# The mixer's per-head root mean square: in 64 rows and spread by matmuls, with the gate products ahead of the scan

### Which function is being tuned?

```python
proj = x @ in_proj_w.T                                # x: 4096 tokens of 256 on each core
q, k, v, a, g = split(proj, 5)                        # 16 heads of 16 channels each
q = q * rsqrt(mean(q * q, axis=head) + eps)           # one number per head and token
k = tanh(k)
a = clip(sigmoid(a + 2.0), 0.6, 0.9995)
u = k * v
# in chunks of 64 tokens: prefix = cumprod(a); states = prefix * (state + cumsum(u / max(prefix, 1e-6)))
gate = sigmoid(g)
y = gate * (q * states) + (1.0 - gate) * v
x = x + RES * (y @ out_proj_w.T)
x = x + RES * (silu(rms(x) @ fc_w.T) @ proj_w.T)
```

### Which lines change?

The block matrix becomes a [128, 2, 32] one that sums each head into one row. The squares of a segment go through eight float32 matmuls with 128 moving columns, each into its own 32 rows of a 128x128 PSUM tile (16 of every 32 rows are in use: 64 rows), and they are issued within the input projection, after its fifth tile. ScalarE takes the root of this small tile there, and VectorE, behind the prefix scan, its reciprocal, scaled and split into two float16 parts. Sixteen float16 matmuls with one-hot matrices (spread) write the reciprocals back to all channel rows in two places of psR, which VectorE reads in its product and thereby frees. The gate is applied ahead: (g - 1) * v and q * g are formed before the product with the state, and mixed is acc * r - (g - 1) * v. The one-hot matrices are made on GpSimd at the stage's start. The table of ring places is now a list, so that the places freed by VectorE and by ScalarE are told apart.

```diff
@@ -1522,7 +1522,12 @@
         n1, n2 = c.sb("n1", [P, DH]), c.sb("n2", [P, DH])
         scale1 = c.sb("scale1", [P, NT])
         t1, t2, t3 = c.sb("t1", [P, NT]), c.sb("t2", [P, NT]), c.sb("t3", [P, NT])
-        heads = c.sb("heads", [P, P])
+        HG = P // GT
+        RS = 16.0
+        heads = c.sb("heads", [P, DH, HG])
+        spread = c.sb("spread", [P, GT, DH, P], F16)
+        rs, ri = c.sb("rs", [P, P]), c.sb("ri", [P, P])
+        rip = c.sb("rip", [P, 2, P], F16)
         goes_on = c.sb("goes_on", [P, NS])
         two_bias, q_eps, r_eps = c.sb("two_bias", [P, 1]), c.sb("q_eps", [P, 1]), c.sb("r_eps", [P, 1])
         y = c.sb("y", [P, GT, D])
@@ -1532,7 +1537,7 @@
         five = c.sb("five", [P, PARTS, DH, SEG])
 
         FIVE = (five, odd[:].rearrange("p (f h n) -> p f h n", f=PARTS, h=DH))
-        qq, rq = seg("qq"), seg("rq")
+        qq = seg("qq")
         first, prefix, ratio, acc, mixed = (seg(n) for n in ("first", "prefix", "ratio", "acc", "mixed"))
         state = c.sb("state", [P, DH])
         x1 = c.sb("x1", [P, GT, D])
@@ -1569,16 +1575,26 @@
 
             return sum(uses(e) for e in range(-2, n))
 
-
-        def proj_base(n):
-            return before(n, lambda e: TILES_P * runs(e + 1) + MF * runs(e - 1) + DH * runs(e))
-
-        def rms_base(n):
-            return proj_base(n) + TILES_P * runs(n + 1)
-
-        def fc_base(n):
-            return rms_base(n) + DH * runs(n)
-
+        RMS_AT = 4
+        ring = []
+        for e in range(-2, NS + 2):
+            for m in range(TILES_P):
+                ring += [("proj", e, m)] if runs(e + 1) else []
+                ring += [("rms", e, 0)] if runs(e) and m == RMS_AT else []
+            ring += [("wide", e, hh) for hh in range(DH) if runs(e)]
+            ring += [("fc", e, m) for m in range(MF) if runs(e - 1)]
+        ring_of = {u: i for i, u in enumerate(ring)}
+
+        def fills(u):
+
+            return ring_of[u] + 1
+
+        def copies(u):
+
+            return sum(e[0] != "wide" for e in ring[:ring_of[u] + 1])
+
+        def place(u):
+            return ring_of[u] % PR
 
         def turns_h1(n):
             return before(n, lambda e: 2 * runs(e - 1) + 2 * runs(e + 2))
@@ -1609,14 +1625,23 @@
                 pool.memset(r_eps[:], 1e-6)
 
                 pool.wait_ge(consts, 2)
-                hv = heads[:].rearrange("p (h d) -> p h d", d=HD)
-                pool.affine_select(out=hv, in_=hv, compare_op=ALU.is_ge, fill=0.0, base=0,
-                                   pattern=[[-HD, P // HD], [0, HD]], channel_multiplier=1).then_inc(consts, 1)
+                pool.affine_select(out=heads[:], in_=heads[:], compare_op=ALU.is_ge, fill=0.0, base=0,
+                                   pattern=[[P, DH], [-HD, HG]], channel_multiplier=1).then_inc(consts, 1)
                 pool.memset(goes_on[:].rearrange("p (b s) -> p b s", s=SEQ // SEG)[:, :, 0:1], 0.0)
 
                 pool.wait_ge(consts, 3)
-                pool.affine_select(out=hv, in_=hv, compare_op=ALU.is_ge, fill=0.0, base=HD - 1,
-                                   pattern=[[HD, P // HD], [0, HD]], channel_multiplier=-1).then_inc(consts, 1)
+                pool.affine_select(out=heads[:], in_=heads[:], compare_op=ALU.is_ge, fill=0.0, base=HD - 1,
+                                   pattern=[[-P, DH], [HD, HG]], channel_multiplier=-1).then_inc(consts, 1)
+
+                pool.memset(spread[:], 1 / RS).then_inc(spread_made, 1)
+                for j in range(GT):
+                    of = spread[:, j]
+                    pool.wait_ge(spread_made, 2 * j + 1)
+                    pool.affine_select(out=of, in_=of, compare_op=ALU.is_ge, fill=0.0, base=HD * HG * j,
+                                       pattern=[[P, DH], [1, P]], channel_multiplier=-HD).then_inc(spread_made, 1)
+                    pool.wait_ge(spread_made, 2 * j + 2)
+                    pool.affine_select(out=of, in_=of, compare_op=ALU.is_ge, fill=0.0, base=HD - 1 - HD * HG * j,
+                                       pattern=[[-P, DH], [-1, P]], channel_multiplier=HD).then_inc(spread_made, 1)
 
                 def low_turned(src, parts, base, done):
 
@@ -1655,6 +1680,40 @@
                             mm = pe.transpose(psT[:, (2 * hh + b) * P:(2 * hh + b + 1) * P],
                                               src[:, 2 * half + b, hh * P:(hh + 1) * P], ident[:])
                     mm.then_inc(turned, 1)
+
+                def free(u):
+
+                    i = ring_of[u]
+                    if i >= PR:
+                        last = ring[i - PR]
+                        if last[0] == "wide":
+                            pe.wait_ge(wide_used, DH * last[1] + last[2] + 1)
+                        else:
+                            pe.wait_ge(emptied, copies(last))
+
+                def squares(n):
+
+                    free(("rms", n, 0))
+                    pe.wait_ge(qq_ready, n + 1)
+                    for hh in range(DH):
+                        for j in range(GT):
+                            mm = pe.matmul(psR[HG * j:HG * (j + 1), place(("rms", n, 0)), 0:P], heads[:, hh, :],
+                                           qq[:, hh, j * P:(j + 1) * P], start=(hh == 0), stop=(hh == DH - 1),
+                                           tile_position=(0, HG * j))
+                    mm.then_inc(filled, 1)
+
+                def widen(n):
+
+                    pe.wait_ge(ri_ready, n + 1)
+                    if n == 0:
+                        pe.wait_ge(spread_made, 2 * GT + 1)
+                    for hh in range(DH):
+                        free(("wide", n, hh))
+                        for j in range(GT):
+                            for part in range(2):
+                                mm = pe.matmul(psR[:, place(("wide", n, hh)), j * P:(j + 1) * P], spread[:, j, hh, :],
+                                               rip[:, part, :], start=(part == 0), stop=(part == 1))
+                        mm.then_inc(filled, 1)
 
                 def mlp(n, tiles):
 
@@ -1691,30 +1750,29 @@
 
                         pe.wait_ge(h1_parts, 2 * (n + 2))
                         for m in range(TILES_P):
-                            at = proj_base(n) + m
-                            wait_count(pe, emptied, at - PR + 1)
+                            free(("proj", n, m))
                             for hh in range(DH):
                                 for e, (wpart, hpart) in enumerate(PASSES):
-                                    mm = pe.matmul(psR[:, at % PR, :], wip[:, wpart, hh, m * P:(m + 1) * P],
+                                    mm = pe.matmul(psR[:, place(("proj", n, m)), :], wip[:, wpart, hh, m * P:(m + 1) * P],
                                                    h1p[:, hpart, hh, :], start=(hh == 0 and e == 0),
                                                    stop=(hh == DH - 1 and e == 2))
                             mm.then_inc(filled, 1)
+                            if m == RMS_AT and runs(n):
+                                squares(n)
+                    elif runs(n):
+                        squares(n)
                     if runs(n + 2):
 
                         pe.wait_ge(y_ready, n + 3)
                         turn(y, turns_h1(n), 0)
-                    if runs(n):
-
-                        pe.wait_ge(qq_ready, n + 1)
-                        for hh in range(DH):
-                            at = rms_base(n) + hh
-                            wait_count(pe, emptied, at - PR + 1)
-                            pe.matmul(psR[:, at % PR, :], heads[:], qq[:, hh, :], start=True, stop=True
-                                      ).then_inc(filled, 1)
+                    if runs(n) and runs(n + 1):
+                        widen(n)
                     if runs(n + 2):
                         turn(y, turns_h1(n), 1)
 
                     mlp(n - 2, (0, 1))
+                    if runs(n) and not runs(n + 1):
+                        widen(n)
                     if runs(n - 1):
 
                         pe.wait_ge(h2_ready, n)
@@ -1729,11 +1787,10 @@
                         if n == 1:
                             pe.wait_ge(weights_ready, 3)
                         for m in range(MF):
-                            at = fc_base(n) + m
-                            wait_count(pe, emptied, at - PR + 1)
+                            free(("fc", n, m))
                             for hh in range(DH):
                                 for e, (wpart, hpart) in enumerate(PASSES):
-                                    mm = pe.matmul(psR[:, at % PR, :], wfp[:, wpart, hh, m * P:(m + 1) * P],
+                                    mm = pe.matmul(psR[:, place(("fc", n, m)), :], wfp[:, wpart, hh, m * P:(m + 1) * P],
                                                    h2p[:, hpart, hh, :], start=(hh == 0 and e == 0),
                                                    stop=(hh == DH - 1 and e == 2))
                             mm.then_inc(filled, 1)
@@ -1768,9 +1825,15 @@
```

(59 more changed lines are left out.)

### What does the profiler show before the change?

One profiled execution on the slowest core, in us unless ns is written; L12 is line 12 of the kernel. 1 busy time (PEld: TensorE's weight loads), 2 busy tenths in 40 slices (PEclk: granted clock), 3 DMA queues, 4 the chain that ended last, 5 costly groups with the idle time before them and its releaser, 6 DMA issues. The chain is left out here.

```text
span 2410.5 us, 76032 instructions; the slowest of 8 cores (2400.3 to 2410.5 us)
## 1 busy us (share of the span) xinstructions
PE 2144.0 (89%) x31094; PEld 1598.6 (66%) x31094; DVE 2029.8 (84%) x6565; ACT 1455.6 (60%) x2402; POOL 1286.9 (53%) x1349
## 2 busy tenths in 40 slices
PE   3379999999999999966999975699999989779997
PEld 3168888888888889933565653488888974342323
DVE  7799999999999999558889947999999847749864
ACT  3657777777777777544656534577777641026781
POOL 2487777777777777411434232887887820001110
PEclk7689999999999999987999997799999999978998
DMA  8411000000000000010000007000000000021100
GB/s 223 146 40 77 7 7 8 9 8 7 7 7 7 7 9 3 3 61 0 1 1 1 1 1 233 2 23 16 16 8 7 3 3 1 23 57 22 26 9 10
DMA packets 64882, 66.42 MB, mean 28 GB/s; under 512 B 36902, under 2 KB 57494, under 8 KB 63126
## 3 DMA queue, kind: packets, MB, share of 16 engines
q1 hardware_dynamic: 64022, 60.71, 8.5%
q10 hardware_dynamic: 512, 0.85, 0.1%
HBM read 43.57 MB, written 17.83 MB: 25 GB/s over the span
## 5 line engine op out<-in xcount | busy, mean ns | idle before, releaser
L609 POOL TENSOR_SCALAR peer0b_left<-peer0b_iota,peer0b_ixT 128x128 f16<-128x128 f16 x512 | 437.1, 871 | 58.1 <-PE peer0b_psA L737 58.1
L697 PE MATMUL peer0b_psO<-peer_yTp,peer_keyin 128*128 128x128 f16 x6144 | 388.8, 220 | 0.0
L717 PE MATMUL peer0b_psX<-peer_keyout,peer0b_GP 128*128 128x256 f16 x3072 | 376.7, 273 | 0.0
L697 PEld LDWEIGHTS peer0b_psO<-peer_yTp,peer_keyin 128*128 128x128 f16 x6144 | 356.9, 98 | 18.9
L717 PEld LDWEIGHTS peer0b_psX<-peer_keyout,peer0b_GP 128*128 128x128 f16 x3072 | 289.9, 98 | 29.0
L795 ACT ACTIVATE peer0b_psO<-peer0b_psO 128x512 f32<-128x512 f32 x256 | 149.0, 582 | 144.8 <-PE peer0b_psO L697 143.7
L609 POOL TENSOR_SCALAR peer1b_left<-peer1b_iota,peer1b_ixT 128x128 f16<-128x128 f16 x256 | 218.1, 870 | 27.3 <-PE peer1b_psA L737 27.3
L697 PE MATMUL peer1b_psO<-peer_yTp,peer_keyin 128*128 128x128 f16 x3072 | 195.7, 221 | 0.0
L717 PE MATMUL peer1b_psX<-peer_keyout,peer1b_GP 128*128 128x256 f16 x1536 | 188.1, 273 | 0.0
L697 PEld LDWEIGHTS peer1b_psO<-peer_yTp,peer_keyin 128*128 128x128 f16 x3072 | 179.8, 99 | 8.6
L2430 ACT ACTIVATE attb_pt<-attb_psE 128x512 f32<-128x512 f32 x256 | 132.5, 605 | 53.0 <-PE attb_psE L2376 52.5
(11 more groups left out here) (437 smaller groups left out, 4884.2 us busy)
## 6 DMA issues: line engine op xcount, KB each, us to landing
peer_yTp<-yT_scratch SPq DMA_DIRECT2D x48, 128.0 KB, 2.1
all_x<-in_x SPq DMA_DIRECT2D x4, 1024.0 KB, 14.3
peer0a_raw<-in_key_inT SPq DMA_DIRECT2D x16, 256.0 KB, 3.6
yT_scratch<-peer0a_yTh SPq DMA_DIRECT2D x16, 256.0 KB, 4.2
peer0b_raw_out<-in_key_out SPq DMA_DIRECT2D x16, 256.0 KB, 3.0
keys_scratch<-peer_keyin SPq DMA_DIRECT2D x2, 2048.0 KB, 8.0
keys_scratch<-peer_keyout SPq DMA_DIRECT2D x2, 2048.0 KB, 8.0
peer_keyin<-keys_scratch SPq DMA_DIRECT2D x2, 2048.0 KB, 14.7
```

The lines of the kernel that those rows point to most:

```text
L609: ins = pool.tensor_scalar(left[:, 1, n, :], iota128[:], ixT[:, v % 2, n:n + 1], None, ALU.is_equal)
L697: mm = pe.matmul(bank(t, g)[:, j * P:(j + 1) * P], keyin[:, kp, at:at + P], yTp[:, t % RT, yp, h, :], start=(j == 0 and h == 0 and n == 0) ...
L717: mm = pe.matmul(psX[:, t % 2, 0:D], GP[:, g % RING, gp, j * P:(j + 1) * P], keyout[:, kp, jj * D:(jj + 1) * D], start=(jj == 0 and n == 0 ...
```

### How long did it take before?

| what | value |
|---|---|
| median of three runs | 2414.49 us (2410.53 to 2498.37) |
| profiled execution, its own time | 2412.22 us |
| its span, slowest core (core 2) | 2410.5 us |
| busy share, whole span: PE, DVE, ACT, POOL | 89%, 84%, 60%, 53% |
| mixer, first input projection to last fc tile | 1051 to 1425 us |
| start of the mixed write of segments 0, 1, 6 and 7 | 1101.0, 1139.5, 1352.3, 1391.9 us |
| from 1092 to 1133 us: PE, DVE, ACT busy; granted clock | 23.85, 37.28, 16.99 of 41 us; 0.76 |
| from 1214 to 1255 us: PE, DVE, ACT busy; granted clock | 39.37, 37.86, 24.55 of 41 us; 1.00 |

### What was predicted before the run?

TensorE was taken to set the pace in the mixer's middle. Six middle segments at 3.3 us each give +20 us, less 12 gained at the ends: +5 to +8 us, hence 2418 us, between 2404 and 2431.

### Did it help?

New time over old: 1.0214, so slower.

| | before | after |
|---|---|---|
| median of all runs | 2416.64 us (2410.53 to 2498.37, 4 runs) | 2486.52 us (2465.41 to 2587.24, 4 runs) |
| ratio after to before | | 1.0214, 95% interval 1.0162 to 1.0265 |
| profiled execution, span of its slowest core | 2412.22 us, 2410.5 us (core 2) | 2471.07 us, 2469.4 us (core 6) |
| mixer's output projection of segment 0 begins | 1102.3 us | 1099.8 us |
| the same of segment 7 | 1394.0 us | 1444.6 us |

The ratio leaves out runs that were disturbed on one die, so it is smaller than that of the medians. By it the change makes the kernel 2.1% slower, some 52 us, where 2418 us was forecast. The mixer shows most of it: from the output projection of segment 0 to that of segment 7 pass 344.8 us instead of 291.7, that is 53.1 of the 58.9 us between the two profiled spans.

A forecast was written before the change was run, and what follows sets the result against it.

The forecast's parts named there:

- TensorE sets the pace in the middle and VectorE's reciprocal lies in slack: Mixer's middle segments: TensorE is busy nearly all of 42.6 us; VectorE's 6.55 us reciprocal ends well before the output projection.
- Moving the squares into the projection costs 1.8 us: Middle segments: squares, formerly hidden behind ScalarE's work, lengthen the input projection by about 1.8 us; the pause behind it stays.
- overlapping column tiles: Squares in the input projection: the total of +5 to +8 us would be less if column tiles overlap; no size given.
- The wait for h2 is 1.5 us: Middle segments: later first residual and gate products ahead of the second norm make h2's turn wait about 1.5 us more.
- The sum: A middle segment grows by 1.8 + 1.5 = 3.3 us, perhaps 1 to 4; six of them give +20 us.
- 12 us come back at the ends: Mixer's ends: mixed values come about 9 us earlier at the first segment and some 3 us at the last.
- clearly slower case: Three-slot PSUM ring stalls input projection and fc stage 8 us in six segments: +48 us, 2463 us; over 2% slower 0.02.

### Why was the prediction wrong?

What was measured has a cause in two parts. First, in the changed kernel VectorE waits until the root of the squares is there (14.25 us idle in one middle segment) and then does 18 us of work, the two gate products included, before the second norm gives h2; TensorE, which sets the pace of the mixer, waits for h2 for 3.2 to 3.6 us in most full-clock segments, and the granted clock is half for the first matmuls behind such a wait. On a core that kept the full clock otherwise the kernel was 28.9 us longer (2435.2 against 2406.3 us), which alone is more than the forecast allowed. Second, the changed kernel met a granted clock of 0.81 on some pairs of cores: from about 1105 to 1265 us in the mixer, with a fall to 0.50 in between while TensorE waited, and on some of these again from about 1395 to 1495 us. In one execution the first stretch alone made a core 17.2 us longer (2452.4 us), and both made another 31.1 us longer (2466.3 us). With only the second norm moved ahead of the gate products the waits for h2 left the middle segments, no core of the profiled execution had the 0.81, and the ratio fell from 1.021 to 1.003 (0.9998 to 1.0057). Neither half of the change does this by itself: the kernel before with only the gate products moved measured 0.9991, and the changed kernel with the gates left at the end 1.0030. These three ran on another chip than the changed kernel when it was repeated, so they show what the order on VectorE costs, but not that it brings the 0.81.

Point by point:

- **TensorE sets the pace in the middle and VectorE's reciprocal lies in slack: right.** The reciprocal fell from 6.55 to 0.95 us in each of eight segments, and no middle segment became shorter.
- **Moving the squares into the projection costs 1.8 us: mis-sized.** Sixteen records over 32 output rows each took 0.65 us; over all 128 rows they took 1.95 us. That overlapping column tiles would make it less was named and not priced. The projection and its pause together grew by 0.7 us (from the start of the output projection to the second turn of y 21.03 us against 20.35).
- **The wait for h2 is 1.5 us: mis-sized.** The first residual was forecast to end about 5 us later and ended 3.9 us later (17.0 instead of 13.1 us after the start of the output projection); the two gate products (3.4 us together) then filled the 2.1 us that VectorE had waited there for the root of the norm, and went beyond it. So h2 came 5.7 us later (30.1 instead of 24.4 us after the same start). In the kernel before h2 had been ready 1.7 us ahead of its turn, and since the squares were short TensorE was only 0.7 us late. What was saved on the squares was waited at h2: 5.7 - 1.7 - 0.7 = 3.3 us, and 3.2 was measured in such a segment.
- **The sum left the clock behind a pause out: the step that failed in the middle.** 24 matmuls behind the wait take 4.03 instead of 2.78 us; from the turn of h2 to the fc stage it is 7.8 us instead of 6.1. In some segments the longer pause at the second turn of y (2.45 instead of 1.63 us) does the same: 48 matmuls take 7.07 instead of 5.40 us. On the core without the 0.81 a middle segment became (1342.6 - 1149.4) / 4 = 48.3 us against 42.6: 5.7 us more, where 3.3 was forecast. Behind a wait of 3.6 us for h2 the granted clock was 0.50 from 1291 to 1293 us and 1.00 from 1295 us on. The Trainium skill, TensorE: Matmul & The Clock Gate, Part 1, "What's actually happening", says that the half-rate clock is the array's default after idle time and that activity releases it. The trace agrees.
- **12 us come back at the ends: the step that failed there.** The first output projection began 2.5 us earlier, not 9: the squares of segment 0 wait in program order for the fifth tile of the next projection, so VectorE stood idle for 4.9 us and could not start its reciprocal before 1085.8 us, with 12.7 us of work still between that and the mixed values; and the mixer's first turn of y also began 2.4 us later. On the core without the 0.81 the last segment gained 1.2 us, not 3, and the interval before it grew by 7.7 us, with a wait for h2 of 5.5 us.
- **The granted clock was taken as given: the largest single miss on the slowest core.** The forecast's clearly slower case was the PSUM ring; TensorE's waits for ScalarE at the ring came to 0.5 us in all from 1095 to 1365 us. It had no case in which the full clock is not granted to a busy TensorE, and that cost up to 31.1 us.

What brings the 0.81 is open. It begins at 1104 to 1108 us, where the kernel with only the norm moved ahead has had the same program so far on every engine (the moved block first runs at 1124 us; its first output projection began at 1099.4 us, that of the hit cores at 1093.4 to 1100.0) and has 1.00. Two cores of the changed kernel itself, in the same execution as the hit ones, have 1.00 there too. So the program up to that point does not decide it. Matmuls in column tiles don't bring it: with three times as many, on the same chip, the clock of the mixer fell only to 0.50, behind waits. Nor does the wait for h2 alone, as the kernels with untiled and with tripled squares have that wait (up to 2.2 us in a middle segment) and not the 0.81 in the mixer. It isn't bound to the mixer either: with tripled squares two cores met it in the stage behind, from about 1575 to 1620 us. All four edits of the changed kernel avoided it in the mixer in their traces, three of them on another chip than the repeated unedited one, which was not tried there. Whether the edit or the chip kept it away is open for these three. The Trainium skill, TensorE: Matmul & The Clock Gate, Part 1, "Seeing it yourself", tells of a peak-current limiter that takes a whole die to 13/16 of the clock (0.81) once a third core of it runs dense matmuls, and holds it while the load lasts. The level agrees with the trace. The rest does not: in one execution cores 4 and 5 had 0.81 from 1190 to 1230 us and cores 6 and 7 of the same die 0.96 and 0.91, and in the kernel before all eight cores stood at 1.00 from 1150 to 1310 us with TensorE busy for 153 of the 160 us.

### What carries over to other kernels?

When an engine off the critical path is relieved, look at the order of what it does next, not at its busy time: here VectorE's busy time fell (from 36 to 28 of 40 us in a full-clock stretch) and the one result that TensorE needed came 5.7 us later, because a new early wait and two early products stood ahead of it in program order. Two changes that each cost next to nothing can cost together when both draw on the same slack, so measure them one by one and then together. Price each new pause of TensorE with the slower matmuls behind it: behind waits for h2 of 3.2 to 3.6 us in middle segments, 7.5 to 8.9 us passed from the turn of h2 to the fc stage instead of 6.1. And compare core by core within one execution: the cores that kept the full clock told the cost of the order apart from that of the clock.

### What did the runs show of the hardware?

- Eight float32 matmuls (16 records) with 128 columns took 0.65 us in four column tiles of 32 rows, 1.95 us over all 128 rows; the tripled set of 48 records took 1.52 us.
- A granted clock of 0.81 stood from 1144 to 1264 us and, on fewer cores, from 1396 to 1496 us, with lower values only around pauses of TensorE; some pairs of cores had it and others of the same die and execution did not. A kernel with 0.9 us more TensorE work per segment, which did not meet it in the mixer, was faster on the same chip than the one that did (1.0143 against 1.0203), so a slower granted clock can outweigh the work that is saved.
- VectorE's product of 1024 columns took 1.22 to 1.23 us in one place and 2.17 to 2.18 us in others, the same instruction. The product of q and g, which stood ahead of h2 in the changed kernel, took 2.17 us at the median there and 1.22 us with the norm ahead of it. What lengthened it was not tested.
